# Blanking the expert slots beside the attention, and converting half of the expert weights one layer of the program earlier

## The diff under test

The two writes that blank `slots` move from the preparation into the stream of the attention, where only SP waits for them. `wqk` is loaded ahead of `lam` and `sub`; `wv` and `wc` get semaphores of their own; the scaling of `wc` moves into DVE's stream, at item 2. The memory of the expert weights is allocated before the low rank layer, which now also loads x = 0 to 3 and converts them among its own steps; its w2, b2, `layer` and `ab` lie in slots 5 to 8. Its round trip through `scratch` is issued by ACT. In the expert stage only x = 4 to 8 are left: in each of five tiles (`SCALED_AT`: 2, 5, 8, 11, 15) one is scaled, its `find_tops` lies in the tile before, in two halves, and its conversion in four pieces of one layer in that tile and the next. `route` runs after the first shared tile's hidden part, and the rows are turned in tiles 2 to 9. In the cut diff, a parenthesis stands for what it describes.

```diff
@@ differential_block, SP
                 for i, w in enumerate(("bn_gamma", "bn_beta")):
-                    sp.dma_start(bnw[:, i, :], ...).then_inc(ph.small_loaded, 16)
+                    sp.dma_start(bnw[:, i, :], ...).then_inc(ph.affine_loaded, 16)
+                for i, w in enumerate("qk"):
+                    sp.dma_start(wqk[:, i, :, :], ...).then_inc(ph.weights_loaded, 16)
                 (lq1, lk1, lq2, lk2 -> lam; subln_w -> sub)
-                (wqk, wv, wc -> weights_loaded)
+                sp.dma_start(wv[:, :, :], ...).then_inc(ph.wv_loaded, 16)
+                sp.dma_start(wc[:, :, :], ...).then_inc(ph.wc_loaded, 16)
                 sp.dma_start(x1T[:, :, :], ...).then_inc(ph.residual_loaded, 16)
                 sp.wait_ge(ph.blank_set, 1)
-                sp.dma_start(slots ..., blank ...).then_inc(ph.blanked, 16)
-                sp.wait_ge(ph.blanked, 16)
-                sp.dma_start(slots ...[:, :, GOAL_AT:ROW], nowhere ...).then_inc(ph.blanked, 16)
@@ differential_block, DVE
-                dve.wait_ge(ph.small_loaded, 16 * (6 + P // VD))
+                dve.wait_ge(ph.affine_loaded, 32)
                 (three steps on affine)
+                dve.wait_ge(ph.small_loaded, 16 * (4 + P // VD))
                 (lambda and sub)
-                dve.wait_ge(ph.weights_loaded, 16 * 4)
-                dve.tensor_scalar(wc[:, :, :], wc[:, :, :], sub[:, 0:1], None, ALU.mult)
@@ diff_stream
+                (SP: the two writes to slots, removed above)
                 sp.wait_ge(ph.blanked, 32)
...
+                pe.wait_ge(ph.weights_loaded, 16 * 2)      (first; wv_loaded and wc_scaled before their first use)
...
+                        if (i, s) == (2, 7):
+                            dve.wait_ge(ph.wc_loaded, 16)
+                            dve.tensor_scalar(wc[:, :, :], wc[:, :, :], sub[:, 0:1], None, ALU.mult).then_inc(ph.wc_scaled, 1)
@@ module
+EARLY = 4
+SCALED_AT = (2, 5, 8, 11, 15)
+class ExpertWeights:                 (memory, tops, lows, wg; raw, parts, load_small, load as they were in expert_stream)
@@ low_rank_layer, SP
-                (w2, b2, base -> loaded; wait biased; scratch <- b2; wait stored; ab <- scratch)
+                sp.dma_start(w2, ...).then_inc(ph.w2_loaded, 16)
+                sp.dma_start(b2, ...).then_inc(ph.b2_loaded, 16)
+                sp.dma_start(base[:, :, :], ...).then_inc(ph.b2_loaded, 16)
+                for x in range(EARLY):
+                    experts.load(sp, io, x, ph.weights_loaded[x])
@@ low_rank_layer, DVE
-                dve.wait_ge(ph.loaded, 16 * 5)
                 step(dve.tensor_copy(aeT[:, :, :], pst[:, 0, 0:DC * B]...))
+                beside = {3: (0, 0), 5: (0, 1), 6: (1, 0), 7: (1, 1)}
+                dve.wait_ge(ph.b2_loaded, 32)
                 for g in range(8):
                     dve.wait_ge(ph.pe_done, 3 + g)
                     dve.tensor_tensor(b2[...], pst[0:B, g % 7, :], b2[...], ALU.add).then_inc(ph.biased, 1)
+                    if g in beside:
+                        find_tops(*beside[g])
+                for x in range(2, EARLY):
+                    for k in range(2):
+                        find_tops(x, k)
                 (four adds to layer)
+                dve.wait_ge(ph.tops_turned, 1)
+                (diag from small_ps; wait tops_spread; tops, mult; scales_ready)
+                part2(0)
+                add_out(0)
+                add_out(1)
+                part2(1)
+                add_out(2)
+                add_out(3)
+                for x in range(2, EARLY):
+                    part2(x)
+                dve.wait_ge(ph.small_loaded, 64)
@@ low_rank_layer, ACT
                 answer(rs[:, 1:2], rs[:, 0:1], ACT.Sqrt)
+                experts.load_small(act, io, ph.small_loaded)
+                act.wait_ge(ph.loaded, 32)
                 (two Gelu)
+                act.wait_ge(ph.biased, 8)
+                act.dma_start(scratch, b2).then_inc(ph.stored, 16)
+                act.wait_ge(ph.stored, 16)
+                act.dma_start(ab, scratch...).then_inc(ph.factors, 16)
+                act.wait_ge(ph.scales_ready, 1)
+                for x in range(EARLY):
+                    if x >= 1:
+                        act.wait_ge(ph.part2_ready, 2 * x - 1)
+                    for k in range(2):
+                        act.activation(experts.parts(x, 0, k), experts.raw(x)[:, k, :], ACT.Copy, scale=mult[:, x, k:k + 1]
+                                       ).then_inc(ph.part1_ready, 1)
@@ low_rank_layer, PE       (waits loaded, w2_loaded; g % 7; and after the four ab products)
+                pe.wait_ge(ph.tops_found, 2 * EARLY)
+                pe.transpose(small_ps[0:2 * EARLY, 0:P], found[:, :], ident[:, :]).then_inc(ph.tops_turned, 1)
                 for b in range(B):
+                    if b == 1:
+                        pe.wait_ge(ph.tops_reduced, 1)
+                        pe.matmul(small_ps[:, P:P + 2 * EARLY], ones[...], diag[:, 1:], ...).then_inc(ph.tops_spread, 1)
                     (product of batch b)
+        in_flight.rejoin()
         ph.rejoin()
@@ expert_stream, SP
-                (wg, lows; load(x) for x in range(E); wait part2_ready E; load(E))
+                for x in range(EARLY, E):
+                    experts.load(sp, io, x, ph.weights_loaded[x])
+                sp.wait_ge(ph.part2_ready, 2 * (E - EARLY))
+                experts.load(sp, io, E, ph.weights_loaded[E])
@@ expert_stream, PE
-                (wait loaded ... wait made, ranked; two counting products; wait part2_ready 1)
+                (gates; turn_tops(0, E + 2); spread_tops(0, E + 2))
                 for n in range(ALL + 1):
-                    if n < NT // 2:
-                        turn_rows(2 * n)
-                        turn_rows(2 * n + 1)
+                    if 2 <= n < NT // 2 + 2:
+                        turn_rows(2 * n - 4)
+                        turn_rows(2 * n - 3)
...
+                    if n == 1:     (wait made, ranked; the two counting products)
+                    if n == 2:
+                        pe.wait_ge(ph.goals_ready, 1)
                     if 1 <= n < NT:
                         output_turned(n - 1)
+                    if n in SCALED_AT:
+                        turn_tops(SCALED_AT.index(n) + 1, 2)
+                        spread_tops(SCALED_AT.index(n) + 1, 2)
+                    if n == NT + 1:
+                        pe.wait_ge(ph.part2_ready, 2 * (E - EARLY) + 2)
@@ expert_stream, ACT       (part1(x, layer): one layer)
-                    if n < NT // 2:                     (copy_rows(2n), copy_rows(2n + 1))
+                    if 2 <= n < NT // 2 + 2:            (copy_rows(2n - 4), copy_rows(2n - 3))
-                    if n + 1 < NT or NT <= n + 1 < ALL:
+                    if n + 1 < ALL:
                         first_half(n + 1)
+                    if n == NT:
+                        part1(E, 1)
                     for k in range(2):
                         (four Gelu, hparts 0)
+                        if k == 0 and n - 1 in SCALED_AT and n - 1 != SCALED_AT[-1]:
+                            part1(EARLY + SCALED_AT.index(n - 1), 1)
-                    if n < NT and n % 2 == 1 and n // 2 + 1 < E:
-                        part1(n // 2 + 1)
-                    if n == NT - 1:
-                        part1(E)
+                    if n in SCALED_AT:
+                        part1(EARLY + SCALED_AT.index(n), 0)
@@ expert_stream, DVE       (find_tops(x, layer), part2(x, layer): one layer; rank() is the head of route() up to max)
-                (x2T top, find_tops(0), reduce_tops(0), scales(0), route(), part2(0), second_half(0))
+                (x2T top, one reduce over all lows), rank(), reduce_tops(0, E + 2), bounds(0, EARLY), second_half(0)
                 for n in range(ALL + 1):
                     if n + 1 < ALL:
                         second_half(n + 1)
+                    if n - 1 in SCALED_AT[:-1]:
+                        part2(EARLY + SCALED_AT.index(n - 1), 0)
+                    if n == NT:
+                        part2(E, 1)
+                    if n in SCALED_AT:
+                        reduce_tops(SCALED_AT.index(n) + 1, 2)
                     if n < ALL:
                         for k in range(2):
                             (hparts 1)
+                            if k == 0 and n in SCALED_AT:
+                                scales(EARLY + SCALED_AT.index(n))
+                            if n + 1 in SCALED_AT:
+                                find_tops(EARLY + SCALED_AT.index(n + 1), k)
+                    if n == 0:
+                        route()
                     if n >= 1:
                         take_out(n - 1)
-                    (find_tops at even n; reduce_tops, scales, part2 at odd n, for x = n // 2 + 1)
+                    if n - 1 in SCALED_AT[:-1]:
+                        part2(EARLY + SCALED_AT.index(n - 1), 1)
+                    if n == NT - 1:
+                        part2(E, 0)
```

(14 more changed lines are left out.)

363 lines of the change are left out of this document (200 added, 163 removed).

## The computation

```python
x = x + L0_attn(L0_cond(x, cond))      # hyperbolic block, then differential attention, 16 heads
x = x + L0_ffn(L0_cond2(x, cond))      # low rank layer, then a mixture of 8 experts, top 2, and a shared one
x = x + L1_attn(L1_cond(x, cond))      # gated scan, then linear attention
x = x + L1_ffn(L1_cond2(cond, x))      # GRU over 512 steps, then a tree of nodes

# L0_cond2: per batch a 256 x 256 matrix of rank 8 is added to base_layer
h  = gelu(layernorm(cond) @ w1 + b1);  xw = h @ w2 + b2        # w2: 256 x 4096
out = x + x @ (base_layer + A_b @ B_b.T)                       # A_b, B_b are the halves of xw[b]
# L0_ffn: router logits x @ gate_w.T, the two highest, softmax over the two
out = sum_e combine[t, e] * (gelu(x @ W1[e] + b1[e]) @ W2[e] + b2[e]) + gelu(x @ sW1 + sb1) @ sW2 + sb2
```

## The kernel as it stood

| | |
|---|---|
| median of three runs | 3959.83 us |
| the profiled execution | 3957.2 us, its span 3955.5 us |
| differential attention, preparation | 604 to 642 us |
| differential attention, stream | 642 to 1458 us |
| low rank layer | 1458 to 1526 us |
| experts up to the first matmul of a shared tile | 1526 to 1567 us |
| 16 shared tiles, up to the first expert tile's matmul | 1567 to 1766 us |
| 39 expert tiles | 1766 to 2057 us |
| closing, scan, linear attention | 2057 to 2400 us |
| GRU | 2400 to 3700 us |
| tree | 3700 to 3955 us |

### One profiled run, no edit

One profiled execution on the slowest core, in us unless ns is written; L12 is line 12 of the kernel. 1 busy time (PEld: TensorE's weight loads), 2 busy tenths in 40 slices (PEclk: granted clock), 3 DMA queues, 4 the chain that ended last, 5 costly groups with the idle time before them and its releaser, 6 DMA issues. The chain is left out here.

```text
span 3955.5 us, 110154 instructions
## 1 busy us (share of the span) xinstructions
PE 3366.3 (85%) x44400; PEld 2183.8 (55%) x44400; DVE 2097.2 (53%) x8270; ACT 1513.6 (38%) x4247; POOL 621.6 (16%) x361
## 2 busy tenths in 40 slices
PE   7896764899999966669986788899999999999899
PEld 3322441222333223557763344479999899999566
DVE  6314453555555515653337544447777777777554
ACT  3465541455454521656652211232222222222222
POOL 0000000567666731401110000000000000000000
PEclk8678886999999977789997899965555555555999
DMA  1000003000000015001111000100000000000000
GB/s 65 1 1 11 1 0 106 1 1 1 1 1 1 1 49 182 34 28 38 37 58 39 25 0 0 53 3 4 4 4 4 5 4 4 4 4 4 6 8 8
DMA packets 53361, 79.47 MB, mean 20 GB/s; under 512 B 11862, under 2 KB 43307, under 8 KB 51980
## 3 DMA queue, kind: packets, MB, share of 16 engines
q1 hardware_dynamic: 49040, 61.76, 4.7%
q0 software_dynamic: 3408, 9.34, 0.7%
q10 hardware_dynamic: 436, 1.59, 0.1%
HBM read 56.01 MB, written 16.67 MB: 18 GB/s over the span
## 5 line engine op out<-in xcount | busy, mean ns | idle before, releaser
L1303 DVE TENSOR_REDUCE diff_mx<-diff_m_ps 128x1 f32<-128x512 f32 x512 | 329.9, 686 | 353.6 <-PE diff_m_ps L1158 353.6
L2644 PE MATMUL gru_sums<-gru_take,gru_u 128*128 128x4 f16 x12288 | 479.2, 167 | 4.7 <-issue 3.9
L2644 PE MATMUL gru_sums<-gru_keep,gru_u 128*128 128x4 f16 x12288 | 471.3, 166 | 1.5
L2644 PEld LDWEIGHTS gru_sums<-gru_take,gru_u 128*128 128x128 f16 x12288 | 432.0, 105 | 4.9 <-issue 4.0
L2644 PEld LDWEIGHTS gru_sums<-gru_keep,gru_u 128*128 128x128 f16 x12288 | 410.8, 104 | 16.9 <-issue 1.2
L1260 ACT ACTIVATE diff_probs<-diff_s_ps 128x512 f32<-128x512 f32 x512 | 277.9, 594 | 221.6 <-PE diff_s_ps L1152 220.5
L1152 PE MATMUL diff_s_ps<-diff_qk 32*128 32x512 f32 x1024 | 292.5, 645 | 63.3 <-DVE diff_mx L1303 55.7
L2644 PE MATMUL gru_sums<-gru_rh,gru_u 128*128 128x4 f16 x6144 | 277.6, 170 | 27.5 <-DVE gru_rh L2713 4.3
L1158 PE MATMUL diff_m_ps<-diff_qk 32*128 32x512 f32 x1024 | 294.2, 651 | 6.4 <-DVE diff_mx L1303 6.4
L1349 POOL TENSOR_TENSOR diff_sums<-diff_sums,diff_probs 128x2048 f32<-128x2048 f32 x64 | 289.4, 4522 | 31.4 <-ACT diff_probs L1260 31.1
L2644 PEld LDWEIGHTS gru_sums<-gru_rh,gru_u 128*128 128x128 f16 x6144 | 235.2, 106 | 69.9 <-DVE gru_rh L2713 6.6
(11 more groups left out here) (474 smaller groups left out, 5728.3 us busy)
## 6 DMA issues: line engine op xcount, KB each, us to landing
moe_weights<-in_L_ffn_W SPq DMA_DIRECT2D x16, 1024.0 KB, 12.8
expert_slots<-diff_blank SPq DMA_DIRECT2D x1, 5031.0 KB
stream_a<-expert_slots SPq DMA_DIRECT2D x39, 129.0 KB, 2.0
lora_w<-in_L_cond_w_R SPq DMA_DIRECT2D x1, 4096.0 KB
moe_both<-expert_pairs SPq DMA_DIRECT2D x4, 1024.0 KB, 9.6
stream_b<-in_x SPq DMA_DIRECT2D x4, 512.0 KB, 10.3
hyp_wf<-in_L_cond_w_f SPq DMA_DIRECT2D x2, 1024.0 KB, 8.4
stream_b<-in_xT SPq DMA_DIRECT2D x1, 2048.0 KB, 13.3
```

What stands on the lines that cost most here:

```text
L1303: dve.tensor_reduce(mx[:, i % 2, kt, at:at + 1], m_ps[:, m % 3, :], X_AXIS, ALU.max).then_inc(ph.maxes_ready, 1)
L2644: last = pe.matmul(sums[:, par, g, m * B:(m + 1) * B], part[:, g, c, m * P:(m + 1) * P], state[:, c * B:(c + 1) * B], start=False, stop=(l ...
```

## On the chip

Change in run time: -1.5%.

The changed kernel takes 3900.15 us (median of 4 runs, 3880.85 to 3903.85) against 3959.51 beside it (4 runs, 3948.97 to 3960.59): ratio 0.9849, 95% interval 0.9817 to 0.9881. 3889 was forecast with a range of 3862 to 3930, so the time lies inside, 11 us above the forecast. The gain is 1.5 per cent. One of the ten executions of the first experiment took 4575.78 us at a granted clock of 0.60, where the others have 0.78 to 0.79; its ratio leaves that one out, and its median holds it.

What follows compares the result with a forecast made beforehand. No engine was taken to bound the touched stages; handovers do. The terms -24.8 + 0.8 + 18 - 25.5 - 39 = -70.5, from the three-run median 3959.8 us, gave 3889, range 3862 to 3930.

Steps and rivals of the forecast that it cites:

- Attention, -24.8: Attention's preparation: without SP's two blanking writes it ends at 617.2 instead of 642.03, 24.8 us saved.
- The 0.8 for scaling `wc`: Attention's stream: scaling `wc` moves into DVE's stream and costs between 0 and 0.8 us, 0.8 taken.
- Low rank layer, +18: Low rank layer: added finds and conversions, DVE-bound from the first low part, end it at 1544.2 against 1526.2.
- the trip: Low rank layer: the factors' round trip through `scratch`, taken as 8.2 us beside expert loads, 6.2 alone.
- the equal share: Low rank layer: transfers of both queues share equally, so the factors' round trip takes 12.4 us; end at 3893.
- Experts up to tile 2, -25.5: Experts' head: tile 2's matmuls start 41 us after the stage's start instead of 66.5.
- Tiles, -39: Shared tiles 2 to 15: first expert tile comes 134 us after tile 2, before 173.
- The old pace: Shared tiles: slowest handover still sets each tile, 173 us from tile 2 on; 3928 in all, chance 0.10.
- the serial tiles: Shared tiles from tile 2: stages no longer overlap, 230 us against 173; 3985 in all, chance 0.05.
- better hiding: Shared tiles: conversion pieces hide better, 80 us instead of 107 until tile 12; 3863 in all, chance 0.14.
- slow early loads: Low rank layer: loads at 178 GB/s hold the adds to `layer` until 1533, 23 us more; 3912, chance 0.08.
- blanking on the path: Attention: something in the stream still waits for SP's writes, the 24.8 us stay; 3914 in all, chance 0.05.

Runs made afterwards that it cites:

- the first experiment: The kernel before with only the attention part of the change (edits in `differential_block` and `diff_stream`): 3932.71 us, ratio 0.9942 [0.9915, 0.9970].

## Afterwards

### Why the prediction was right, and where it was off

- **Attention, -24.8: -23.0.** Right in place and reason: SP alone held the barrier, and without its writes the small loads behind `wqk` do (with them ahead the preparation is 9.4). They were there 620.7 - 608.9 = 11.8 us after the start (9.8 forecast), and that is the difference. The 0.8 for scaling `wc` can't be seen in a stream that scatters by several us: 816.3 to 815.5.
- **Low rank layer, +18: +19.8.** The steps came in the order given. w2's matmuls started 18.4 us after the layer's start (16.7 assumed); the trip took 7.0 (8.2 assumed, 6.2 before), so two errors partly cancel; the scales were there 59.3 after the start (58.7 forecast), since the stand behind batch 0 was in the sum. From there 28.5 against 27.2. The rule of the Trainium skill that the prediction weighed (DMA: Bandwidth & Descriptors, Issuing engines are not separate DMA queues) says that the transfers interleave; the equal share, and with it 12.4 for the trip, is the prediction's own reading, and it takes the loads to last through the whole trip. They didn't: their last packet ended at 1480.34, ahead of the trip's second transfer (issued at 1480.80), which took 2.53 us as before (2.52), and only the first was longer, 4.47 against 3.64. An equal share over the 4.0 us in which the loads ran beside the trip would make 8.2. In the four profiles with most overlap, 7.3 to 7.6 us, the trip took 8.3 to 8.5, where an equal share makes 9.8 to 10.0. So it pays for the sharing, but less than an equal share.
- **Experts up to tile 2, -25.5: -24.9.** `hidden(0)` at 19.6 after the start (19.4), tile 2 at 41.6 (41).
- **Tiles, -39: -32.5.** This is the step that was mis-sized. For the cycles of three tiles 28.8, 28.8 and 27 were forecast, and 32.3, 31.2 and 27.4 came. "The next tile: two copies and the turn between 1.9, tokens 0.5, two Gelu halves 4.4, the second piece 2.0: 8.9" takes the tile's matmuls to be there when ACT comes to them; in fact PE's `hidden(n + 1)` stands behind its second row turn, the turn behind ACT's first copy, and that copy behind ACT's wait for the scales and its piece. So ACT stands 1.63 us ahead of Gelu, and tile 3 took it 10.2 (1580.12 to 1590.30). In the scaled tile the sum has 7.1 up to the end of `output_turned`; in tile 5 it was 10.0 (1597.99 to 1608.00), with its two blocks of 48 matmuls at 4.29 and 3.27 us instead of 2.85 each, and ACT standing 1.75 and 1.01 ahead of its copies. With the copies ahead of the piece the cycles are 28.9, 29.0 and 25.0, so most of what the sum lacks hangs on this order. That the stretch is then 133.8 us, where 134 was forecast, is in part luck: 106.1 up to the issue of the ninth expert's load (109) and 27.7 from there to the first expert tile (24.7). In the changed kernel these are 114.4 and 26.1.
- **Sum.** -61.4 in the touched stages against -70.5; of the 9.1 between them 6.5 are in the tiles. From the profiled execution, 3957.2 - 61.4 = 3895.8; the median of the four runs is 3900.15.
- **Rivals.** The old pace (173) and the serial tiles (230) are refuted by 140.5, better hiding (80 us from tile 2 to the ninth expert's load) by 114.4; slow early loads by the last add of `layer`, which ended 52.3 us after the layer's start and not 74.7 (1533 less 1458.3); blanking on the path by the preparation of 14.6.

### What to carry to other kernels

Work that is moved has to be priced in the order of the engine that does it: a copy of 0.6 us that stands behind a wait of its own engine costs that wait to the engine that needs the copy (here 4.03 us of PE's). The first place to look is a bank with one buffer that two engines hand to and fro. When a wait goes, look what is late next and what the earlier start brings: 5.2 us taken out ahead of the attention's stream were lost within its first 100 us. Where executions scatter by more than an edit is worth, compare the lengths of stages, know how far each scatters in kernels that leave it alone, and split the stage at the edit: one layer became 2.7 us shorter, 2.1 of it ahead of the edit.

### What was not expected of the hardware

- In code that no kernel alters, the time to the preparation was 580 to 609.5 us, with the granted clock of the first 570 us at 0.81 to 0.85; more than any of the orders turned round here gained.
- An earlier start made the beginning of the stream slower, reproducibly (first squares at 105.6 us twice, against 99.1 to 99.8), with a lower granted clock in three of the first four windows of 20 us (0.82, 0.69 and 0.87, against 0.86, 0.83 and 1.00).
- A round trip through device memory of 6.2 us took 7.0 to 8.5 us with the last of four experts' loads (2 MB each) still running for 3.5 to 7.6 us of it, and 6.2 in the one run with three loads, which had landed 1.9 us before it began.
- Issuing one load can hold an engine: with the large loads queued, ACT's issue of a 4 KB load took 8.18 us and SP's of a 1 MB load 12.46 us, where their other issues in this layer took 0.3 to 1.3 (ACT) and 0.3 to 4.7 (SP).
